# A recommendation tower in Bass: resident weights, earlier comparisons, and a last layer in four column groups

**Trace summary.** One profiled execution on the slowest core, in us unless ns is written; L12 is line 12 of the kernel. 1 busy time (PEld: TensorE's weight loads), 2 busy tenths in 40 slices (PEclk: granted clock), 3 DMA queues, 4 the chain that ended last, 5 costly groups with the idle time before them and its releaser, 6 DMA issues.

```text
span 813.9 us, 10068 instructions
## 1 busy us (share of the span) xinstructions
PE 779.1 (96%) x3856; PEld 283.6 (35%) x3856; DVE 635.6 (78%) x564; ACT 275.8 (34%) x461; POOL 562.6 (69%) x557
## 2 busy tenths in 40 slices
PE   2789999999999999999998999999998999999998
PEld 1233333333333333333332333333333333333333
DVE  3578878777987888888786888888887888989940
ACT  0636215214453335115354324213453332501101
POOL 6777777777777778788787677888777877641000
PEclk9989999999999999999999999999999999999999
DMA  7923223227998866679899676878789667776410
GB/s 189 296 70 79 57 75 79 78 67 164 240 232 208 175 142 152 168 172 201 178 203 232 142 154 133 196 175 186 176 184 234 158 147 159 164 149 131 97 34 0
DMA packets 36740, 123.67 MB, mean 152 GB/s; under 512 B 10531, under 2 KB 10915, under 8 KB 28245
## 3 DMA queue, kind: packets, MB, share of 16 engines
q0 software_dynamic: 24976, 84.18, 51.9%
q1 hardware_dynamic: 11716, 38.85, 14.7%
HBM read 54.83 MB, written 0.01 MB: 67 GB/s over the span
## 4 chain that ended last, share of the span: by engine, by line
PE 67%; POOL 13%; DMA 9%; issue 5%; DVE 4%; ACT 1%; SPq 0%; POOLq 0%; DVEq 0%; PEldq 0%
PE main_ps L504 35%; PE z_ps L535 14%; POOL emb L366 11%; PE x_ps L564 7%; DMA prod<-prod 7%; DVE prod L620 4%; PE x_ps L460 3%; PE main_ps L564 3%; PE main_ps L473 2%; POOL prod L378 2%; DMA h<-in_tbl 1%; DMA emb<-in_tbl,idx 1%; PE z_ps L473 1%; PE main_ps L505 1%; ACT quad_t L654 1%
## 5 line engine op out<-in xcount | busy, mean ns | idle before, releaser
L620 DVE TENSOR_TENSOR prod<-main_ps,quad_t 128x1024 f32<-128x1024 f32 x448 | 517.3, 1217 | 122.4 <-PE main_ps L505 113.3
L366 POOL DMA_INDIRECT emb<-in_tbl,idx x488 | 498.1, 1021 | 151.1 <-issue 142.3
L504 PE MATMUL main_ps<-e_t,w_sb 64*128 64x512 f32 x992 | 464.1, 606 | 0.4 <-ACT quad_t L654 0.2
L505 PE MATMUL main_ps<-e_t,w_sb 64*128 64x512 f32 x992 | 464.1, 606 | 0.0
L504 PEld LDWEIGHTS main_ps<-e_t,w_sb 64*128 64x128 f32 x992 | 175.0, 187 | 244.6 <-issue 172.3
L535 PE MATMUL z_ps<-prod,const_sb 128*32 128x512 f32 x1320 | 174.6, 602 | 10.6 <-DMA prod<-prod 10.5
L505 PEld LDWEIGHTS main_ps<-e_t,w_sb 64*128 64x128 f32 x992 | 175.0, 187 | 0.0
L643 ACT ACTIVATE e_t<-x_ps 128x512 f32<-128x512 f32 x61 | 36.4, 597 | 270.1 <-PE x_ps L460 270.0
L654 ACT ACTIVATE quad_t<-x_ps 32x512 f32<-32x512 f32 x212 | 124.2, 586 | 2.5
L378 POOL DMA_DIRECT2D prod<-prod x65 | 64.6, 994 | 56.9 <-DVE prod L620 53.7
L535 PEld LDWEIGHTS z_ps<-prod,const_sb 128*32 128x32 f32 x1320 | 32.1, 108 | 134.7 <-DVE prod L620 88.6
(11 more groups left out here) (29 smaller groups left out, 170.6 us busy)
## 6 DMA issues: line engine op xcount, KB each, us to landing
prod<-prod POOLq DMA_DIRECT2D x65, 1024.0 KB, 9.7
w_sb<-in_w SPq DMA_DIRECT2D x65, 512.0 KB, 7.8
emb<-in_tbl,idx POOLq DMA_INDIRECT x488
z_sb<-in_ids_c SPq DMA_DIRECT2D x3, 512.0 KB
h<-in_tbl SPq DMA_DIRECT2D x5, 250.0 KB
w_sb<-in_w SPq DMA_DIRECT2D x1, 1024.0 KB, 13.8
z_sb<-in_ctx SPq DMA_DIRECT2D x32, 4.0 KB
z_sb<-in_tbl SPq DMA_DIRECT2D x1, 312.5 KB
```

The source lines that it names most:

```text
L366: pool.indirect_dma_start(out=emb[:, n % G_SLOTS, s, odd * EMBED:(odd + 1) * EMBED], out_offset=None, in_=tables[f], in_offset=bass.Indire ...
L504: nc.tensor.matmul(main_ps[:, slot, :], w_sb[LOW, w, :], e_duo(low)[LOW, :], start=True, stop=True)
L505: nc.tensor.matmul(main_ps[:, slot + 1, :], w_sb[UP, w, :], e_duo(up)[UP, :], start=True, stop=True).then_inc(mains, 1)
L620: nc.vector.tensor_tensor(prod[:, s:s + 2, :], main_ps[:, slot:slot + 2, :], e_q, ALU.mult).then_inc(products, 1)
```

**Timings so far.**

| | before |
|---|---|
| time, median of 3 runs | 815.44 us (815.34 to 817.17) |
| the profiled execution: time, span | 815.71 us, 813.9 us |
| PE busy | 779.1 us (96%) |
| DVE busy | 635.6 us (78%) |
| GpSimd busy | 562.6 us (69%), and 142.3 us between its gathers put down to "issue" |
| PE waiting for a fold's DMA (`z_ps<-prod` L535 <- DMA `prod<-prod`) | 10.5 us in 10 waits, the longest 2.5 us |
| a fold's DMA, issue to landing | median 9.7 us |
| weight parts (`w_sb<-in_w`) | x65, 512 KB each, median 7.8 us to landing |
| DMA busy share, 200 to 260 us | 1.03 |

**Computes.**

```python
e = jnp.stack([tbl_f[ids[:, f]] for f in range(32)], axis=1)      # 2048 x 32 x 64, f32
p, q = e[:, ids_x, :], e[:, ids_y, :]                             # all 496 pairs of fields
z = jnp.einsum('bpj,bpj->bp', jnp.einsum('bpi,pij->bpj', p, w), q)  # w: 496 x 64 x 64
h = jnp.concatenate([z, dense_ctx], axis=1)                       # 2048 x 512
h = jnp.maximum(h @ W_top1 + b_top1, 0.0)                         # 512 wide
h = jnp.maximum(h @ W_top2 + b_top2, 0.0)                         # 256 wide
y = h @ W_top3                                                    # 2048 x 1
```

**Change tried.** Three things change. (1) The weight parts of the first ten rounds (5 of 16) are loaded once and stay; the other 11 parts pass through a ring of 3, in the same 64 slots, so 49 parts are loaded in place of 64. (2) The ids, the tables and the row numbers of the comparisons get semaphores of their own: VectorE's comparisons wait for ids and row numbers alone, TensorE's selection for the tables. The constant is loaded in two pieces, and the order of the first loads differs. The third compared duo, which stood after the third unit, now stands ahead of the first unit on all engines (`n = 0 if m in COMPARED`). (3) The last layer, a 1 x 512 product for each of two slices of its input, becomes four products of 1 x 128 each, which write to partitions 0, 32, 64 and 96 of the bank; ScalarE copies the four quarters out with four instructions in place of one.

```diff
--- before.py
+++ after.py
@@ -94,9 +94,10 @@
 FINAL_STAR = {q: FIRST[g] + 2 for q, g in STAR_GROUP.items()}
 
 ROUNDS_KT = NGROUP // KTILES
-W_SLOTS, W_PART = 64, 8
-W_PARTS = W_SLOTS // W_PART
+
+W_PART, W_STAY, W_RING = 8, 5, 3
 PARTS_TILE = NGROUP * SLOTS4 // W_PART
+PASSING = [(t, k) for t in range(TILES) for k in range(W_STAY, PARTS_TILE)]
 MAIN = 3
 P_ROUNDS = 4
 PAST = 3
@@ -174,7 +175,7 @@
         for m in ARRIVE if t == 0 else range(DUOS - 1, -1, -1):
             j = DUOS - 1 - m
             if t == 0:
-                n = max(min(FIRST_DUO[m] - 1, unit0(DUO_AT[j] + 1) if j > 12 else NUNIT), 0)
+                n = 0 if m in COMPARED else max(min(FIRST_DUO[m] - 1, unit0(DUO_AT[j] + 1) if j > 12 else NUNIT), 0)
             else:
                 n = min(unit0(NGROUP * t + DUO_AT[j]), NUNIT * t + FIRST_DUO[m])
             at[m] = last = max(n, last)
@@ -258,7 +259,7 @@
         emb = sb("emb", [P, G_SLOTS, SUBS, P])
         e_t = sb("e_t", [P, E_SLOTS + MIX_SLOTS, TILE])
         quad_t = sb("quad_t", [P, Q_SLOTS, 2, TILE])
-        w_sb = sb("w_sb", [P, W_SLOTS, P])
+        w_sb = sb("w_sb", [P, (W_STAY + W_RING) * W_PART, P])
         prod = sb("prod", [P, 8 * P_ROUNDS, TILE])
         z_sb = sb("z_sb", [P, 2, KTILES, TILE])
         h1 = sb("h1", [P, HID1 // P, TILE])
@@ -278,7 +279,9 @@
         ctx_in = [sem("ctx_in"), sem("ctx_in_last")]
         idx_in = [sem("idx_first"), sem("idx_rest")]
         compare_in = [sem(f"compare_in{m}") for m in COMPARED]
-        w_in = [sem(f"w_in{k}") for k in range(W_PARTS)]
+        table_in = [sem(f"table_in{m}") for m in COMPARED]
+        iota_in = sem("iota_in")
+        w_in = [sem(f"w_in{k}") for k in range(W_STAY + W_RING)]
         gathered = [sem(f"gathered{s}") for s in range(G_SLOTS)]
         hot_made = sem("hot_made")
         hot_used = sem("hot_used")
@@ -398,31 +401,41 @@
 
         @block.sync
         def _(sp):
-            def load_weights(n):
-                if n >= W_PARTS:
-
-                    t, k = divmod(n - W_PARTS, PARTS_TILE)
+            def load_part(k, place):
+                sp.dma_start(w_sb[:, W_PART * place:W_PART * place + W_PART, :], wsrc[:, W_PART * k:W_PART * k + W_PART, :])\
+                  .then_inc(w_in[place], 16)
+
+            def load_passing(n):
+                if n >= W_RING:
+
+                    t, k = PASSING[n - W_RING]
                     sp.wait_ge(mains, unit0(NGROUP * t + 2 * k + 2))
-                a, s = W_PART * (n % PARTS_TILE), W_PART * (n % W_PARTS)
-                sp.dma_start(w_sb[:, s:s + W_PART, :], wsrc[:, a:a + W_PART, :]).then_inc(w_in[n % W_PARTS], 16)
-
-            def load_compared(i):
-                m = COMPARED[i]
-                at = TILE * COMPARED_FIELDS.index(2 * m)
+                load_part(PASSING[n][1], W_STAY + n % W_RING)
+
+            def load_ids(i):
+                at = TILE * COMPARED_FIELDS.index(2 * COMPARED[i])
                 sp.dma_start(z_flat[:, at:at + 2 * TILE].bitcast(I32), ids_c[i:i + 1, :].partition_broadcast(P)).then_inc(compare_in[i], 16)
-                for f in (2 * m, 2 * m + 1):
-                    sp.dma_start(table(f), tables[f].rearrange("(p k) e -> p (k e)", p=CHUNK)).then_inc(compare_in[i], 16)
+
+            def load_tables(i):
+                for f in (2 * COMPARED[i], 2 * COMPARED[i] + 1):
+                    sp.dma_start(table(f), tables[f].rearrange("(p k) e -> p (k e)", p=CHUNK)).then_inc(table_in[i], 16)
 
             sp.dma_start(idx[:, 0, :], ids[:, 0, :]).then_inc(idx_in[0], 16)
-            sp.dma_start(const_sb[:, :], const).then_inc(const_in, 16)
-            load_compared(0)
-            load_compared(1)
-            load_weights(0)
-            load_compared(2)
+            load_ids(0)
+            sp.dma_start(const_sb[:, P + 122:], const[:, P + 122:]).then_inc(iota_in, 16)
+            load_tables(0)
+            load_ids(1)
+            sp.dma_start(const_sb[:, 0:P + 122], const[:, 0:P + 122]).then_inc(const_in, 16)
+            load_tables(1)
+            load_ids(2)
+            load_part(0, 0)
+            load_tables(2)
 
             sp.wait_ge(gathered[0], 16 * DUO_GATHERS)
-            for n in range(1, W_PARTS):
-                load_weights(n)
+            for k in range(1, W_STAY):
+                load_part(k, k)
+            for n in range(W_RING):
+                load_passing(n)
             sp.dma_start(idx[:, 1:, :], ids[:, 1:, :]).then_inc(idx_in[1], 16)
             for dst, src in ((w1_sb, w1), (w2_sb, w2)):
                 sp.dma_start(dst[:, :, :], src).then_inc(mlp_in, 16)
@@ -430,9 +443,8 @@
                 sp.dma_start(dst[:, :], src).then_inc(mlp_in, 16)
             for kind, t, n in EVENTS:
                 if kind == "end":
-                    part = PARTS_TILE * t + n // 2 + W_PARTS
-                    if n % 2 and part < PARTS_TILE * TILES:
-                        load_weights(part)
+                    if n % 2 and n // 2 >= W_STAY and PASSING.index((t, n // 2)) + W_RING < len(PASSING):
+                        load_passing(PASSING.index((t, n // 2)) + W_RING)
                 elif kind == "z":
                     for i, g in enumerate(STARS):
                         kt, rr = divmod(g, ROUNDS_KT)
@@ -453,6 +465,8 @@
             def transpose_duo(t, m):
                 n = RING[t, m]
                 pe.wait_ge(gathered[n % G_SLOTS], 16 * DUO_GATHERS * (n // G_SLOTS + 1))
+                if n == 0:
+                    pe.wait_ge(const_in, 16)
                 if X_FREE["duo", t, m]:
 
                     pe.wait_ge(evicted, X_FREE["duo", t, m])
@@ -462,7 +476,7 @@
 
             def select_duo(m):
 
-                pe.wait_ge(compare_in[COMPARED.index(m)], 3 * 16)
+                pe.wait_ge(table_in[COMPARED.index(m)], 2 * 16)
                 bank = duo_bank(0, m)
                 mine = [i for i, step in enumerate(OH_STEPS) if step[0] == m]
                 for i in mine:
@@ -487,15 +501,21 @@
                         else:
                             pe.wait_ge(evicted, EVICTED["duo", t, d])
                 if g % 2 == 0 and p == 0:
-                    part = PARTS_TILE * t + g // 2
-                    pe.wait_ge(w_in[part % W_PARTS], 16 * (part // W_PARTS + 1))
+                    if g // 2 < W_STAY:
+                        pe.wait_ge(w_in[g // 2], 16)
+                    else:
+                        i = PASSING.index((t, g // 2))
+                        pe.wait_ge(w_in[W_STAY + i % W_RING], 16 * (i // W_RING + 1))
                 if n >= MAIN:
 
                     pe.wait_ge(products, n - MAIN + 1)
                 elif n == MAIN - 1:
 
                     pe.wait_ge(evicted, max(EVICTED["duo", 0, m] for m in COMPARED[:2]))
-                slot, w = 2 * (n % MAIN), (NGROUP * SLOTS4 * t + SLOTS4 * g + p) % W_SLOTS
+                slot, w = 2 * (n % MAIN), SLOTS4 * g + p
+                if g // 2 >= W_STAY:
+                    place = W_STAY + PASSING.index((t, g // 2)) % W_RING
+                    w = W_PART * place + SLOTS4 * (g % 2) + p
                 kind, what = GROUPS[g]
                 if kind == "low":
                     low = up = what[p % 2][0]
@@ -544,8 +564,16 @@
                 pe.wait_ge(evicted, EVICTED["mlp", t, 0] - 1 if t == TILES - 1 and n else X_FREE["mlp", t, n])
                 if t == TILES - 1:
                     pe.wait_ge(products, NUNIT * TILES)
-                depth = HID2 // P if n == MLP_STEPS - 1 else KTILES
-                for k in range(depth):
+                if n == MLP_STEPS - 1:
+
+                    for k in range(HID2 // P):
+                        pe.wait_ge(evicted, EVICTED["mlp", t, HID1 // P + k])
+                        for c in range(SUBS):
+                            last = nc.tensor.matmul(bank[32 * c:32 * c + 1, 0:P], w3_sb[:, k:k + 1], h2[:, k, P * c:P * c + P],
+                                                    start=(k == 0), stop=(k == HID2 // P - 1))
+                    last.then_inc(mlp_ps, 1)
+                    return
+                for k in range(KTILES):
                     if n < HID1 // P:
                         if n == 0 and k in (0, KTILES - 1):
                             pe.wait_ge(z_out, KTILES * (t + 1) - (k == 0))
@@ -553,18 +581,14 @@
                             rows = len([g for g in STARS if (g // ROUNDS_KT == KTILES - 1) == (k == KTILES - 1)])
                             pe.wait_ge(ctx_in[k == KTILES - 1], 16 * 2 * rows * (t + 1))
                         lhs, rhs, dst = w1_sb[:, k, n * P:(n + 1) * P], z_sb[:, t % 2, k, :], bank
-                    elif n < MLP_STEPS - 1:
+                    else:
                         m = n - HID1 // P
                         if m == 0:
                             pe.wait_ge(evicted, EVICTED["mlp", t, k])
                         lhs, rhs, dst = w2_sb[:, k, m * P:(m + 1) * P], h1[:, k, :], bank
-                    else:
-                        pe.wait_ge(evicted, EVICTED["mlp", t, HID1 // P + k])
```

(11 more changed lines are left out.)

**Estimate beforehand.** The prediction took TensorE, 96% busy, to bound the kernel, with GpSimd close behind. It summed 815.4 - 6.5 (start) - 1 (weights) - 0.5 (last layer) = 807.4 us and predicted 807.5 us, range 802.5 to 812.5.

**After the run.** New time over old: 0.9881, so faster.

| | before | after |
|---|---|---|
| time, median | 815.39 us (815.33 to 817.17, 4 runs) | 806.19 us (804.52 to 808.28, 4 runs) |
| ratio | | 0.9881, 95% interval 0.9861 to 0.9901 |
| span of the profiled execution | 813.9 us | 805.4 us |

The kernel is 9.2 us faster, 1.2%. First the page of the kernel after: its engines, then its DMA issues (count, size, median time from issue to landing).

What follows compares the result with a forecast made beforehand.

Steps and rivals of the forecast that it cites:

- bound by its own work with GpSimd close behind: Whole kernel: TensorE bounds it at 96% busy; GpSimd waited only some 10 us from the first gather to about 700 us.
- the shorter landings: Folds' DMAs: fifteen weight parts fewer (7.9 MB), where the DMA share was 1.03, shorten landings, worth 1 us net.
- TensorE's waits of 10.5 us: Before the change TensorE already waited 10.5 us for folds; at those points it was said to follow GpSimd.
- The smaller ring: Weight loads: in the strongest opposing case, the smaller ring or the four copies add a little time, giving 816 us.
- 12 us forecast: Start: selections run one behind the other from about 12.5 us; fourth product near 42 us, not 53.89, 12 us earlier.
- 6.5 us forecast: After the start: GpSimd issues the same gathers before the first fold, so 6.5 us of the 12 are kept.
- GpSimd's idle times: From the first fold on: GpSimd can gain only its idle times, 1.24, 2.78 and 3.23 us and some shorter ones.
- strongest way to the other side: Whole kernel: GpSimd's order swallows the whole start, 816 us; no chance of its own (same 0.05, slower 0.02).
- 0.5 us forecast: Last layer: saves at most 1.4 of TensorE's 1.88 us in each of three tiles; 0.5 us in the last stretch counts.
- In the tail it gives nothing: Kernel's end: four copies in place of the 0.59 us one give the last layer's saving back.
- The terms 6.5, 1 and 0.5 us: Savings claimed for the start's kept lead, fewer weight loads and the last layer, taken from 815.4 us to give 807.4.

**Why the prediction was right, and where its terms were not.**

The time, 806.19 us, lies 1.3 us from the 807.5 forecast and within the range, and the kernel is faster, as forecast. The terms behind the sum were sized wrongly, and their errors cancelled: that the total was met so closely is luck.

**The main cause is the weights that stay on chip.** With that part alone the kernel took 809.16 us against 816.54: 7.4 us, as against 3.1 us for each of the other two parts alone and 9.2 us for all three together. The parts don't add up (13.6 us). I read this as all of them drawing on the same waits and on the same drops of the clock; no run took them two by two, and none had the start and the last layer without the weights.

**How the weights pay.** The forecast had TensorE bound by its own work with GpSimd close behind; that held. A round's reduction waits for its fold, a DMA of 1 MB that GpSimd issues and that lands in 9.7 us. In the first ten rounds of a tile the DMA engines were full (share 1.01 from 412 to 450 us), a fold took 10.3 us, and TensorE waited up to 2.48 us. Without weight loads in those rounds the share is 0.89 and a fold takes 7.8 us, though the median over the whole kernel hardly moves (9.5 us against 9.7). TensorE's idle time ahead of the reductions falls from 10.6 to 5.9 us, which is 4.7 us. The clock gives the rest. After the wait of 2.48 us TensorE's granted clock was 0.55 from 437 to 440 us, near the lower of its two levels (1.2 of 2.4 GHz); it fell again after the wait of 1.98 us that ended at 620 us. The mean was 0.96 from 420 to 460 us and 0.91 from 620 to 640 us, which cost some 1.6 and 1.8 us (an estimate); with the weights alone it was 1.00 in both. 4.7 and 3.4 us make 8.1, and this run gains 8.7 us between ScalarE's third copy of z out of its bank (at 200 us) and its last (at 789 us).

The forecast named the shorter landings and gave them 1 us "net", without a working. That is the term that was most in error: it left out that TensorE's waits of 10.5 us, which it names elsewhere, could go, and it left out the clock. Not every such wait lowers the clock: one of 2.77 us, in the run with the new start and ten gathers left out, left it at 1.00. The Trainium skill, "TensorE: Matmul & The Clock Gate", section "What's actually happening", states that the gate halves the array's clock by how busy the engine has lately been; the trace agrees as far as 0.55 stands behind the wait of 2.48 us; what decides between that wait and the one of 2.77 us no run here shows. The smaller ring, which the forecast feared might cost a little, cost nothing that the profile shows: the pair products stood idle for 0.4 us in the whole kernel, before and with the weights alone.

**Where the saved loads lie matters in part.** When the last five parts stayed in place of the first five, with as many loads, the kernel gained 5.0 us, and waits of 2.27 and 2.19 us stood again in the first ten rounds, but not the one of 1.54 us at 249 us. The intervals of the two overlap, so only the waits, not the times, suggest that the place counts. Fewer loads pay in the late rounds too: a wait of 1.35 us there went.

**The start: 12 us forecast, 9.4 measured.** Lead means here how much earlier than in the kernel before the same work begins. The forecast let TensorE work off the first selection at 0.86 us a step from about 12.5 us. It began at 12.76 us, but took 9.26 us for 8 steps, not 6.9, because its first steps ran at half the pace of the later ones. That is 2.4 us. The forecast also had the selections run one behind the other, but between two of them stand TensorE's transposes, 0.9 us each time, so the last selection ended at 39.64 us and not at 34.9. What it allowed from there to the fourth product, 7 us, was in turn too much: it took 4.9. Some 2.6 us of the 9.4 are clock: before, the third selection took 9.71 us behind its idle time, now 7.09. Most of the lead comes from where the third compared duo stands, not from comparisons that wait for ids alone: with that place alone changed the lead was 7.4 us.

**What lasts of it: 6.5 us forecast, about 3 measured.** The mechanism was right. GpSimd has the same gathers ahead of its first fold, so this went out at 187.88 us with the new start alone and at 188.74 us before, and TensorE waited for it and the next ones: 1.70, 3.77, 1.15 and 1.93 us by 250 us, against 0.82 and 1.54 us before. The clock fell after the waits of 3.77 and 1.93 us, and from 190 to 300 us it was 0.97 in place of 1.00. By 288 us the lead was gone in the profiled execution; the median kept 3.1 us. With ten gathers fewer ahead of the first fold (a kernel that leaves some table rows out) it was 9.6 us there and grew to 11.0 at the end, and the kernel took 805.91 us against 817.22, at a clock of 1.00 from 60 us on. The forecast counted GpSimd's idle times as gain that TensorE would get back; with the start alone GpSimd stood idle no less after its first fold than before (waits of 1.58, 1.80, 2.79 and 3.21 us up to 700 us, against 1.92, 2.78 and 3.23), because TensorE, waiting, lost its lead first. The forecast's strongest way to the other side, that GpSimd's order swallows the whole start, is close to what the start alone did; it was the weights that kept the sum.

**The last layer: 0.5 us forecast, 3.1 measured alone** (interval of the ratio 0.9948 to 0.9985, which is 1.2 to 4.2 us). TensorE's time for it fell from 7.5 to 2.7 us over the four tiles. In the three tiles where it stands between rounds, that is 3.6 us. The forecast took most of it for swallowed by waits for folds. These did rise, from 10.6 to 12.4 us, but in the profiled execution the clock fell once less than before, so most of the 3.6 us lasted. In the tail it gives nothing, as forecast: from the last copy of z to the output's DMA it is 23.17 us before and 23.10 us after, since four copies take 1.11 us in place of 0.59.

**Why all three together still end where forecast.** The terms 6.5, 1 and 0.5 us had the order upside down, and their sum of 8.0 us was 1.2 us short. After the change the lead falls from 9.4 us at 200 us to 3.2 at 288, as with the start alone: in this stretch TensorE waits 6.7 us ahead of its reductions in place of 2.4, and the clock is 0.96 from 180 to 220 us. It is at 8.1 by 477 us, as that of the weights grows (0.6 to 4.8 us in the same stretch). Over the whole kernel TensorE waits 14.7 us ahead of its reductions, more than the 10.6 of before and far more than the 5.9 with the weights alone: the earlier start buys waits with a good part of its lead. What the start and the last layer add to the weights is 2 to 3 us, by ratios from different chips (0.992 and 0.9881).

**What to carry to other kernels.**

When an engine that runs ahead of a bottleneck hands it work in a fixed order, find its idle time before the first such hand-over: a lead won earlier than that lasts only as far as this idle time goes. A transfer that the bottleneck waits for was shortened here by taking others off the same DMA engines in that stretch, and this was worth more than a lead of 9.4 us at the start. A median over the whole kernel (9.7 to 9.5 us) doesn't show it; the waits do. Look at the matmul engine's clock after its long waits too, and test the parts of a change one by one, for a right total may hide wrong terms.

**What the runs showed of the hardware.**

- A fold of 1 MB lands later with weight loads beside it: from 412 to 450 us in 7.8 us without them (share 0.89) and in 10.3 us with them (share 1.01). The share alone doesn't set it: with the last five weight parts kept in place of the first five it took 11.6 us at a share of 0.93.
- A drop of the granted clock cost some 1.6 to 1.8 us each time (0.96 over 40 us, 0.91 over 20 us in the kernel before). Idle times of like length, 2.48 and 2.77 us, were followed by one and by none.
- All 65 folds were issued by GpSimd and are bound to its order of gathers. The Trainium skill, "DMA: Bandwidth & Descriptors", section "SWDGE vs HWDGE vs iDMA", states that a DMA that adds as it writes can be issued by GpSimd only; no run here tried another engine.
- TensorE began at half pace while the printed clock was 1.00. In the kernel after, the weight loads of the first selection, two at a time for matmuls that run side by side, stand 0.85 us apart up to 17.09 us and 0.43 us apart from 17.56 us on (timeline, PEld), though the one-hot tiles of the first four steps had been made by 10.32 us. TensorE worked off 10 matmul records in 4 us, then 20 in 4 us, at a printed clock of 1.00 in both windows; why isn't shown:

```profile
15.38 0.24 PEld L487 LDWEIGHTS main_ps<-prod,h 125*64 125x64 f32 x2 [0.62 <-DVE prod L620]
16.23 0.24 PEld L487 LDWEIGHTS main_ps<-prod,h 125*64 125x64 f32 x2 [0.62 <-issue]
...
18.42 0.14 PEld L487 LDWEIGHTS main_ps<-prod,h 125*64 125x64 f32 x2 [0.29 <-issue]
18.85 0.14 PEld L487 LDWEIGHTS main_ps<-prod,h 125*64 125x64 f32 x2 [0.29 <-DVE prod L620]
```

```profile
13.00:17.00 4.00, 4.00 (x10) 1.00 (x10) 1.41 (x4) 0.00 (x0) 2.84 (x4) 1.00 0.43 141
18.00:22.00 4.00, 4.00 (x20) 1.13 (x16) 4.00 (x10) 0.00 (x0) 3.09 (x4) 1.00 0.77 252
```

- Matmuls with one output row each, four side by side on 128 columns, took 2.7 us with the last layer alone changed and 3.2 us with all parts, in place of 7.5 us for the same work, not a quarter of it (1.9 us).
